# Fourth MoE of a four-block network: gates applied to the inner layer, second layer summed over the experts in PSUM

**Profiler page.** The page is one execution under the profiler, slowest core; times in us unless marked ns, Lnnn a source line. Parts: engine busy times, 40 slices in busy tenths (PEclk is TensorE's granted clock), DMA queues, the critical chain, the costliest instruction groups (busy, mean ns, idle before and its releaser), DMA issues.

```text
span 440.8 us, 8998 instructions
## 1 busy us (share of the span) xinstructions
PE 356.3 (81%) x3356; PEld 204.3 (46%) x3356; DVE 375.1 (85%) x1287; ACT 212.7 (48%) x396; POOL 118.7 (27%) x126
## 2 busy tenths in 40 slices
PE   7879988869987477999999988903699597089994
PEld 3347443435775333666666655601344231046663
DVE  3987788899997688799999997788866978788997
ACT  2483455224103224888887764400355343039993
POOL 4000020100000000888888770000000017404442
PEclk9998999989999688999999999965799885589998
DMA  8900000000000000000000000000000001000000
GB/s 325 405 8 1 0 3 0 4 1 1 0 0 1 1 0 1 1 3 4 1 1 3 2 2 1 2 0 0 1 1 0 2 3 26 20 1 1 14 15 24
DMA packets 2938, 9.73 MB, mean 22 GB/s; under 512 B 592, under 2 KB 1232, under 8 KB 2768
## 3 DMA queue, kind: packets, MB, share of 16 engines
q1 hardware_dynamic: 1376, 5.23, 3.1%
q10 hardware_dynamic: 1008, 3.42, 1.9%
q0 software_dynamic: 512, 0.53, 0.5%
HBM read 8.63 MB, written 0.52 MB: 21 GB/s over the span
## 4 chain that ended last, share of the span: by engine, by line
PE 30%; DVE 22%; issue 4%; ACT 2%; POOL 1%; DMA 1%; DVEq 0%; ACTq 0%
PE bank L1481 8%; PE bank L1482 7%; PE bank L1512 6%; DVE both L964 6%; PE bank L1418 2%; DVE hx L1348 2%; DVE rs L1326 2%; PE bank L1878 2%; PE bank L1876 2%; DVE rs L1346 2%; POOL kvx_mem L389 1%; PE bank L1538 1%; DVE bst L677 1%; DVE xn L700 1%; DVE xn L702 1%
## 5 line engine op out<-in xcount | busy, mean ns | idle before, releaser
L361 POOL TENSOR_TENSOR kvx_mem<-kvx_mem 128x512 f16<-128x512 f32 x64 | 74.2, 1163 | 100.1 <-ACT kvx_mem L496 100.1
L1418 PE MATMUL bank<-xs 128*128 128x512 f16 x185 | 52.1, 442 | 37.1 <-DVE bst L677 35.7
L1512 PE MATMUL bank<-w_high,kvx_mem 128*128 128x64 f16 x768 | 60.0, 193 | 4.5 <-POOL kvx_mem L361 1.8
L1512 PEld LDWEIGHTS bank<-w_high,kvx_mem 128*128 128x128 f16 x768 | 52.6, 98 | 16.6 <-POOL kvx_mem L371 3.4
L1512 PE MATMUL bank<-w_low,kvx_mem 128*128 128x64 f16 x768 | 59.8, 193 | 0.0
L1481 PE MATMUL bank<-xs,w_high 128*128 128x512 f16 x128 | 50.1, 391 | 3.3 <-DVE kvx_mem L1018 2.7
L1512 PEld LDWEIGHTS bank<-w_low,kvx_mem 128*128 128x128 f16 x768 | 49.2, 98 | 7.3
L1418 PEld LDWEIGHTS bank<-xs 128*128 128x128 f16 x185 | 19.9, 111 | 66.1 <-DVE bst L677 37.4
L1482 PE MATMUL bank<-xs,w_low 128*128 128x512 f16 x128 | 50.0, 391 | 0.0
L1018 DVE SCALAR_TENSOR_TENSOR kvx_mem<-kvx_mem,bank 128x512 f32<-128x512 f32 x64 | 43.6, 683 | 4.9 <-ACT kvx_mem L491 3.9
L491 ACT ACTIVATE kvx_mem<-bank 128x512 f32<-128x512 f32 x64 | 38.1, 596 | 19.0 <-PE bank L1482 18.9
(11 more groups left out here) (359 smaller groups left out, 746.8 us busy)
## 6 DMA issues: line engine op xcount, KB each, us to landing
kvx_mem<-in_m SPq DMA_DIRECT2D x1, 2560.0 KB, 13.7
pack_l<-in_l ACTq DMA_DIRECT2D x1, 898.5 KB, 18.7
kvx_mem<-in_m SPq DMA_DIRECT2D x1, 768.0 KB, 18.6
pack_c<-in_c ACTq DMA_DIRECT2D x1, 648.0 KB, 5.8
pack_l<-in_l SPq DMA_DIRECT2D x1, 586.5 KB, 15.5
pack_x<-in_x SPq DMA_DIRECT2D x1, 512.0 KB, 5.5
pack_half<-in_half ACTq DMA_DIRECT2D x1, 512.0 KB, 7.8
pack_c<-in_c ACTq DMA_DIRECT2D x1, 512.0 KB, 14.1
```

The costliest lines, as they stand in the source:

```text
L361: nc.gpsimd.tensor_tensor(gl[:, n % DEPTH, :], gw[:, n % DEPTH, :], gh[:, n % DEPTH, :], ALU.subtract).then_inc(S["unit_low_pool"], 1)
L1418: T.matmul(bank[unused][:, :], xs[:, 0:P], xs[:, 0:512], start=True, stop=True)
L1512: mm = T.matmul(out_bank[:, at + 64 * t:at + 64 * t + 64], part[:, n % DEPTH, P * t:P * t + P], w[f"w2_{m}"][:, 64 * un:64 * un + 64], sta ...
```

**Old kernel.**

- time, median of 3 runs: 442.5 us (441.62 to 444.39)
- span of the profiled execution: 440.8 us
- busy over the span: PE, DVE, ACT, POOL: 81%, 85%, 48%, 27%
- 410 to 420 us, of 10 us: PE, DVE, ACT, POOL busy: 9.49, 9.58, 10.00, 4.64 us
- granted TensorE clock, 390 to 430 us: 1.00
- one add of DVE, 128x64 fp32, L964: 276 ns, 128 times
- one product of DVE, 128x512 fp32 (L898, L1018): 681 and 683 ns
- one fp16 remainder of 128x512: DVE L1049, POOL L371: 688 and 1164 ns
- store of 128 KB of the output, issue to landing: 1.8 us

**Task.**

```python
def _L3_ffn_ref(x, gate_w, gate_b, W1, b1, W2, b2):
    B, T, D, H, E = (16, 1024, 64, 128, 8)
    ...
    logits = xf @ gate_w + gate_b
    probs = jax.nn.softmax(logits, axis=-1)
    top2_vals, top2_idx = jax.lax.top_k(probs, 2)
    cw = jnp.zeros((N, Ee), dtype=xf.dtype).at[jnp.arange(N)[:, None], top2_idx].add(top2_vals)

    def step(acc, params):
        w1, bb1, w2, bb2, we = params
        h = jax.nn.gelu(xf @ w1 + bb1, approximate=False)
        y = h @ w2 + bb2
        return (acc + we[:, None] * y, None)
    out, _ = jax.lax.scan(step, jnp.zeros_like(xf), (W1, b1, W2, b2, cw.T))
    return out.reshape(Bb, Tt, Dd)
...
t = t + _L3_ffn_ref(t, L3_ffn_gate_w, L3_ffn_gate_b, L3_ffn_W1, L3_ffn_b1, L3_ffn_W2, L3_ffn_b2)
x = _from_tokens(t, x)
```

**Patch.** In the fourth MoE the gates (fp32) are transposed by PE, stored to DRAM (64 KB), and read back for each unit as one row of 512 gates broadcast to 128 partitions (256 KB, into one of 8 slots). DVE, and POOL for every fourth unit, multiply them into the inner layer; the second layer runs in fp32 with the weights as stationary operand and sums the 8 experts of a chunk in one PSUM bank. The bias is one more product of K = 8 for each half of a chunk. ACT copies the sum, PE transposes it back, and DVE adds it to `res`, once a chunk. ACT makes one Gelu a unit, in a ring of 16 units; the second layer lags 14 units behind the first on PE. The fp16 halves of w2_3, the fp16 bias weights (`last_bias`) and the selector `sel3` go.

```diff
@@ -34,11 +34,11 @@
     "l2": [("samebatch", P, P), ("phi", 64, 96), ("rms", 64, 4), ("phib", P, 24), ("alpha", P, 24),
            ("convw", P, 576), ("convb", P, 64), ("cbT", P, CODES), ("first64", P, 1)],
 
-    "w2": [("w2_0", P, 256), ("w2_2", P, 256)],
+    "w2": [("w2_0", P, 256), ("w2_2", P, 256), ("w2_3", P, 512)],
     "m0": [("w1_0", P, 512)],
     "m1": [("w1_1", P, 2048), ("wu_1", P, 2048), ("w2_1", P, 1024)],
     "m2": [("w1_2", P, 512)],
-    "m3": [("w1_3", P, 1024), ("w2_3", P, 512)],
+    "m3": [("w1_3", P, 1024)],
 }
 STAGED = ("m0", "m1", "m2", "m3")
...
@@ -220,9 +219,16 @@
         gh = kvx_mem[:, 2 * ring:5 * ring // 2].bitcast(fp16).rearrange("p (a c) -> p a c", a=DEPTH)
         gl = kvx_mem[:, 5 * ring // 2:3 * ring].bitcast(fp16).rearrange("p (a c) -> p a c", a=DEPTH)
 
+        FINAL_LAG = 14
+        final = kvx_mem[:, 0:16 * 512].rearrange("p (a c) -> p a c", a=16)
+        bias_gates = kvx_mem[0:8, 16 * 512:20 * 512]
+        final_columns = rk[:, 0:HALF, :].rearrange("p t e -> p (t e)").rearrange("p (e t) -> p e t", t=NT)
+        final_rows = qC[:, 2, :]
+        final_store = nc.dram_tensor("final_store", (P, P), fp32, kind="Internal").ap()
+        SLOTS = 8
+        gates = big[:, 512:512 + SLOTS * 512].rearrange("p (a c) -> p a c", a=SLOTS)
+
         acc_out = big[:, 0:512].rearrange("p (a n) -> p a n", a=2)
-        b2low = sb("b2low", [16, 65])
-        b2both = sb("b2both", [P, 64], fp16)
 
         bank = [ctx.enter_context(nc.psum_tensor(f"bank{i}", [P, 512], fp32)) for i in range(8)]
...
@@ -306,8 +322,21 @@
             sp.wait_ge(S["phis_ready"], 1)
             sp.dma_start(phisum[64:128, :], phisum[0:64, :]).then_inc(S["phis_copied"], 16)
 
+            sp.wait_ge(S["final_in"], 1)
+            sp.dma_start(final_store, final_rows).then_inc(S["final_stored"], 16)
+            sp.wait_ge(S["final_stored"], 16)
+            for j in range(chunks * units[3]):
+                c, e = j // units[3], j % units[3]
+                if j == 4:
+                    sp.dma_start(bias_gates, final_store.rearrange("(e t) q -> e (t q)", t=NT)).then_inc(S["bias_in"], 16)
+                if j >= SLOTS:
+                    sp.wait_ge(*final_gated(j - SLOTS))
+                row = final_store[NT * e + 4 * c, :]
+                everywhere = bass.AP(row.tensor, row.offset, [[0, P], [1, 512]])
+                sp.dma_start(gates[:, (0 + j) % SLOTS, :], everywhere).then_inc(gate_in[(0 + j) % SLOTS], 16)
+
             for c in range(chunks):
-                sp.wait_ge(S["out_added"], added_before(3) + units[3] * (c + 1))
+                sp.wait_ge(S["acc_in"], summed(3, c) + 1)
                 t = slice(4 * c, 4 * c + 4)
                 sp.dma_start(out[:, t, :], res[:, t, :]).then_inc(S["stored"], 16)
...
@@ -355,21 +383,19 @@
                 .then_inc(S["mask4_set"], 1)
             def unit_lows(m):
                 for k in range(chunks * units[m]):
-                    if low_on_pool(m, k):
-                        n = first_unit[m] + k
-                        pool.wait_ge(S["unit_high"], added_before(m) + k + 1)
-                        nc.gpsimd.tensor_tensor(gl[:, n % DEPTH, :], gw[:, n % DEPTH, :], gh[:, n % DEPTH, :],
-                                                ALU.subtract).then_inc(S["unit_low_pool"], 1)
-
-            def plain_lows():
-
-                pool.wait_ge(S["routed"], 1)
-                for k in range(chunks * units[3]):
-                    if low_on_pool(3, k):
-                        n = first_unit[3] + k
-                        pool.wait_ge(S["unit_high"], added_before(3) + k + 1)
-                        nc.gpsimd.tensor_tensor(gl[:, n % DEPTH, :], g[:, n % DEPTH, :], gh[:, n % DEPTH, :],
-                                                ALU.subtract).then_inc(S["unit_low_pool"], 1)
+                    n = first_unit[m] + k
+                    pool.wait_ge(S["unit_high"], added_before(m) + k + 1)
+                    nc.gpsimd.tensor_tensor(gl[:, n % DEPTH, :], gw[:, n % DEPTH, :], gh[:, n % DEPTH, :],
+                                            ALU.subtract).then_inc(S["unit_low_pool"], 1)
+
+            def final_units():
+
+                for j in range(chunks * units[3]):
+                    if final_by_pool(j):
+                        pool.wait_ge(S["act_out"], first_unit[3] + j + 1)
+                        pool.wait_ge(*final_gate_in(j))
+                        nc.gpsimd.tensor_tensor(final[:, j % 16, :], final[:, j % 16, :], gates[:, j % SLOTS, :],
+                                                ALU.mult).then_inc(S["final_pool"], 1)
 
             pool.wait_ge(S["b2_ready"], 1)
...
@@ -452,12 +478,15 @@
                     for k in range(N):
                         n = first_unit[m] + k
                         act.wait_ge(S["h_out"], n + 1)
-                        if n >= DEPTH:
-                            act.wait_ge(S["second_out"], n - DEPTH + 1)
-                        for dst, done in ((g, "act_out"), (gh, "unit_high")):
-                            nc.scalar.activation(dst[:, n % DEPTH, :], bank[k % 4][:, :], ACT.Gelu,
-                                                 bias=K["b1_3"][:, k % units[m]:k % units[m] + 1],
-                                                 scale=1 / WSCALE).then_inc(S[done], 1)
+                        if k >= 16:
+                            act.wait_ge(S["second_out"], n - 15)
+                        nc.scalar.activation(final[:, k % 16, :], bank[k % 4][:, :], ACT.Gelu,
+                                             bias=K["b1_3"][:, k % units[m]:k % units[m] + 1],
+                                             scale=1 / WSCALE).then_inc(S["act_out"], 1)
+                        if k >= FINAL_LAG + units[m] and k % units[m] == FINAL_LAG % units[m]:
+                            copy_out(m, (k - FINAL_LAG) // units[m] - 1)
+                    for c in range((N - FINAL_LAG) // units[m], chunks):
+                        copy_out(m, c)
                     return
                 if m in SPREAD:
...
@@ -834,15 +863,16 @@
                 for d in D:
                     alternate(V.reciprocal(d[2], d[total]))
                 if m in DIRECT:
-                    out_scale = 1 / (WSCALE * CSCALE) if cfg["swiglu"] else 1 / WSCALE
                     for (_, Ex, _, _, _), d in zip(A, D):
-                        last = V.scalar_tensor_tensor(Ex, Ex, out_scale, bc(d[2], E), ALU.mult, ALU.mult)
-                        if m == 3 and d is D[1]:
-                            last.then_inc(S["routed"], 1)
-                            dve.wait_ge(S["routed"], 1)
-                        else:
-                            alternate(last)
+                        alternate(V.scalar_tensor_tensor(Ex, Ex, 1 / (WSCALE * CSCALE), bc(d[2], E), ALU.mult,
+                                                         ALU.mult))
                     dve.wait_ge(S["vec_step"], steps[0])
+                    return
+                if m == 3:
+                    for h, ((_, Ex, _, _, _), d, t) in enumerate(zip(A, D, halves)):
+                        dve.wait_ge(S["vec_step"], steps[0] - 1 + h)
+                        V.tensor_tensor(final_columns[:, :, t].rearrange("p e t -> p t e"), Ex, bc(d[2], E), ALU.mult)\
+                            .then_inc(S["final_ready"], 1)
                     return
                 for (_, Ex, _, _, _), d in zip(A, D):
...
@@ -952,19 +980,6 @@
                                                   ALU.mult, ALU.add)
                 last.then_inc(S["kv1_in"], 1)
 
-            def add_output(m, j):
-
-                U = units[m]
-                c, e = j // U, j % U
-                dve.wait_ge(S["second_out"], first_unit[m] + j + 1)
-                if j >= 1:
-                    dve.wait_ge(S["out_added"], added_before(m) + j)
-                for t in range(4):
-                    x = 4 * c + t
-                    last = V.scalar_tensor_tensor(res[:, x, :], bank[4 + j % 4][:, 64 * t:64 * t + 64],
-                                                  rp[:, x, e:e + 1], res[:, x, :], ALU.mult, ALU.add)
-                last.then_inc(S["out_added"], 1)
-
             def pair_parts(j):
 
                 c, e = j // units[1], j % units[1]
@@ -1040,16 +1055,28 @@
                         low(f"ln{2 * m + 2}", 1)
                 dve.wait_ge(S["out_added"], added_before(m) + N)
 
-            def plain_units(m):
-                N, n0 = chunks * units[m], first_unit[m]
-                for k in range(N + PLAIN_LAG):
-                    if k < N and not low_on_pool(m, k):
-                        n = n0 + k
-                        dve.wait_ge(S["unit_high"], added_before(m) + k + 1)
-                        V.tensor_tensor(gl[:, n % DEPTH, :], g[:, n % DEPTH, :], gh[:, n % DEPTH, :],
-                                        ALU.subtract).then_inc(S["unit_low_vec"], 1)
-                    if k >= PLAIN_LAG:
-                        add_output(m, k - PLAIN_LAG)
+            def final_units(m):
```

(126 more changed lines are left out.)

**Outcome.** Run time went up by 3.2%.

The changed kernel takes 456.4 us (median of 4 runs, 455.4 to 457.2) against 442.4 us before: 1.032 of the time before, 95% interval 1.029 to 1.035. It is 14 us slower.

The account below looks back on a forecast made before the run. The broadcasts were to bound the fourth MoE, PE close beside: gates from 403.8 us, last gate 24 us later near 428, then the tail to 434 against 440.8; so 7 us off 442.5, 435.5 us, range 430 to 440.5.

Parts of the forecast that it names:

- the price of a broadcast: Fourth MoE, DMA: 2 KB packets near 95 ns, 8 on each of 16 engines, so 0.77 us a unit, 24 us in all.
- gates forecast for 403.8: After routing ends at 399.1 us: transpose and copy 0.7, store 1.8, first broadcast about 2.2, so gates from 403.8 us.
- 5.9 forecast: Behind the last gate: POOL product 1.2 us, second layer and bias 1.1, copy, transpose and residual 1.4, output 2.2.
- the 24 us between first and last gate: Fourth MoE: 32 broadcasts at 0.77 us each, putting the last gate near 428 us.
- its strongest way to a slower end: Broadcasts at 1.2 us each: last gate at 442, time about 450 us; a slower result overall was given 0.07.
- A second step: PE in the fourth MoE: 0.92 us a unit while both layers run, then 0.48; some 23.5 us behind the first gates.
- the 0.92: PE's time in us for a unit with both layers, priced from records of the third MoE.
- The bias: End of the fourth MoE: counted with the second layer behind the last gate, 1.1 us together.
- The turning back: End of the fourth MoE: copy, transpose and residual after the second layer, 1.4 us together.
- The new limits: Fourth MoE after the change: broadcasts the new limit at some 24 us, PE close beside at some 23.5 us.

**Why the prediction was wrong.**

The prediction was 435.5 us with 430 to 440.5; measured were 456.4 us.

A unit below is one chunk of 512 tokens through one expert, 32 in all; each needs one broadcast of its gates from DRAM, 256 KB in SBUF.

**The main cause.** The broadcasts of the gates came 1.38 us apart where 0.77 was forecast, because of where their rows lie in DRAM. The gates of one expert fill 8 KB there, and the kernel goes through the experts of a chunk one after the other, so that up to eight broadcasts under way at once read rows at multiples of 8 KB from each other. With the rows of an expert padded to 20 KB, and nothing else changed, the kernel took 441.7 us, 1.000 of the kernel before (0.996 to 1.003), against 456.4 us and 1.032 (1.029 to 1.035) without: the layout is the whole slowdown, about 14 us. The landing of a 256 KB broadcast fell from 9.1 to 4.8 us, the rate from 193 to 309 GB/s. It isn't that 128 packets read one row (with 128 different rows 440.9 us, with one row 20 KB from the next 441.4 us), nor how fresh the data is (written 400 us earlier: 455.7 us), nor that the tensor is internal (as an output tensor 464.3 us), nor the small region (the same 64 KB of a weight tensor: 464.0 us at 8 KB distance, 441.6 us at 2 KB). Nor is it the slots, since with eight broadcasts only, each into a slot of its own, they still came some 1.4 us apart.

The Trainium skill, page "DMA: Bandwidth & Descriptors", section "Latency and other measured facts", says that DMA copies between HBM tensors slow down at row pitches that are large powers of two (207 GB/s at 512 KiB, 103 at 4 MiB), that 4 KiB of padding restores them, and that aliasing of HBM channels is its inference. The runs here agree in kind only: the 8 KB lie between the rows of consecutive transfers, not between the rows of one copy, and padding took 193 GB/s to 309. That the channels are the mechanism no run here shows.

**The step that failed first** was the price of a broadcast. It was built from the durations of packets in the trace of before: 8 packets of 95 ns on each of 16 engines, 0.77 us. For the layouts that are fast this was nearly right: 0.80 to 0.88 us. (The two rows that the 95 ns were read between give 102 ns, so 0.82 us.) But the sum took the packets to last as long here as in other transfers and the engines to be busy all the time, and with rows 8 KB apart one or the other fails. In the changed kernel the packets took 102 ns in the mean, and the engines were busy for only 0.67 of 405 to 430 us; from 410 to 415 us it was 0.57 at 149 GB/s, from 430 to 435 us 0.96 at 163 GB/s, so there the packets were longer. With the weight tensor read at 8 KB distance the engines were busy all the time, at 160 GB/s and about 170 ns a packet. The rest of the sum held within a us or so: the first product with gates came at 405.0 us (gates forecast for 403.8) and 6.6 us lay behind the last gate (5.9 forecast); the 24 us between first and last gate became some 44. The prediction named the broadcasts as its strongest way to a slower end, with 1.2 us each and 450 us; the way was right, and its reason (128 reads of one row, and slots refilled only after use) was not, since with one row read 128 times and the same slots, but rows of the weight tensor 20 KB apart, the time was 441.4 us.

**A second step was mis-sized**, and would have spoiled the range by itself. PE was put at 23.5 us from the first gates on. With the padded store, where PE waits for nothing in between, it took 31.0 us (404.85 to 435.9). A unit with both layers is 1.12 us and not 0.92, because the 0.92 came from the third MoE, where two units of fp32 products stand together, and here each unit's fp32 products alternate with two fp16 products: 17 times 0.20 is 3.4 us. That the alternation is the reason is read from the order of products in the two places; no run changed it alone. The bias was counted once and comes four times, 0.58 us each: 2.3 us on the path of PE, of which the forecast had some 0.5 in its tail. The turning back, four times 0.37 us, was counted once, though three of the four lie on PE's path before its end. And after 2.2 us of waiting for the first gate PE ran at a granted clock of 0.67 in the next 5 us (levels of 2.4 and 1.2 GHz mixed): 5 us at 0.67 do the work of 3.4, so about 1.6 us; the first two units were 1.5 us longer than the later ones.

**What was right.** The kernel before was held by DVE's adds and ACT's second Gelu at 1.16 us a unit, and both went: DVE is busy for 9.5 of 25 us after, and for 16.4 with the padded store, where PE is busy for all 25. The new limits were to be the broadcasts and PE close behind, and that order was measured. But PE at 1.12 us a unit is hardly below the 1.16 us that were to be beaten. What is won are the last 14 units, where PE needs 0.47 us each, between 9 and 10 us. Most of it goes to the start: with the padded store the first fp32 product comes at 404.9 us, 7.1 us after routing ends (397.8), for the transpose, the store (2.2 us from issue to landing), the first broadcast (3.1 us) and a product; before, PE began the second layer at 398.6 us, since only DVE's adds needed the gates. To that come the bias, the turning back and the lower clock. So even with quick broadcasts the change gains nothing: 1.000.

**What stays open.** The internal tensor at 8 KB distance costs 1.38 us a broadcast, the weight tensor and an output tensor at the same distance 1.60; where in DRAM each lies wasn't looked into. Other distances than 2, 8 and 20 KB weren't tried, nor more slots, nor how many broadcasts must be under way for the rows to clash. In the run at 2 KB distance every broadcast also reads 8 KB behind the fourth before it, and by landing (4.8 us) and pace (0.88 us) some five are under way, an estimate; so a pair of rows 8 KB apart does no visible harm there.

**What to carry to other kernels.**

When rows of DRAM are read over and over while several transfers are under way, look at the distance between the rows of consecutive transfers; a distance of 8 KB took the rate from 309 to 193 GB/s here, and to 160 in another tensor, and padding or another order gave it back. Don't take a transfer's rate from the durations of packets in other transfers: take it from the spacing of landings in a stream of the same kind and layout. And take the cost of products on PE from a place with the same order of fp32 and fp16, since 0.48 us became 0.58 us where they alternated.

**What the runs showed of the hardware that was not expected.**

- 256 KB broadcasts with rows 8 KB apart run at 160 GB/s (weight tensor) or 193 GB/s (internal tensor); at 20 KB apart at 309.
- Reading one 2 KB row 128 times costs little against 128 different rows: landing after 5.3 us instead of 4.5, 441.4 us instead of 440.9.
- SP's issue of a broadcast lengthens when the transfers are slow: median 1.26 us in the changed kernel, 0.32 us with the padded store, for the same 128 packets.
